# A mixture-of-experts router run inside the attention loop of a graph layer on one Trainium2 core

## What was changed

The router's work for chunks 0 to 13 is done inside `attend`, two chunks behind: while chunk c runs, the four engines of the core carry chunk c - 2 through transposes, scores, logits, picks, places and scatters. TensorE transposes and scores into accumulator banks 4, 5 and 7 at a chunk's first quad, ahead of that bank's products; logits and places go to columns of banks 0 and 1 that the products don't use. The reciprocal root and the slot arithmetic are on GpSimd, the latter with dependent small steps. `route` is left with two chunks. For room, the source rows are kept by head in five places instead of two whole sets, and are loaded by head. One adjacency conversion of each chunk moves from ScalarE to VectorE (`by_act`).

```diff
 CASTS = 8
 EARLY = 12
 COPIES = 8
-
-
-def load_src(sp, s_dram, ahead, c, H):
-
-    rows = s_dram.rearrange("(u h) n -> u h n", u=1)[:, :, c * CH:(c + 1) * CH].broadcast_to([P, H, CH])
-    sp.dma_start(ahead["src"][c % 2][:, :, :], rows).then_inc(ahead["src_loaded"][c % 2], 16)
+SEATS = 5
+LATE = 2
+BIG = 1e30
+ROOT_MAGIC = float(0x5f3759df)
+ROOT_STEPS = 4
+
+
+def seat(c, h, H):
+
+    return H * c + (0 if h == H - 1 else h + 1)
+
+
+def load_head(sp, s_dram, ahead, c, h, H):
+
+    at = seat(c, h, H)
+    row = s_dram[h:h + 1, c * CH:(c + 1) * CH].broadcast_to([P, CH])
+    sp.dma_start(ahead["src"][at % SEATS][:, :], row).then_inc(ahead["src_loaded"][at % SEATS], 16)
...
-            return Q % 8 == 4
+            return Q % QUADS == 8
...
+        def turned_rows(c):
+
+            return src_of(c + 1, LAST)
...
-                if q == QUADS - 1 and c + 2 < NC:
-                    sp.wait_ge(s_step, QUADS * (c + 1))
+                if q == 4 and 1 <= c < NC - 1:
+                    sp.wait_ge(s_step, QUADS * c)
+                    if c >= LATE:
+                        sp.wait_ge(s_rlgps, c - LATE + 1)
+                    load_head(sp, s_dram, ahead, c + 1, LAST, H)
+                if q == 12 and 1 <= c <= ROUTED:
+                    sp.wait_ge(s_out, 16 * c)
+                    if c >= 2:
+                        sp.wait_ge(s_rsc2, 16 * TILES * (c - 1))
+                    for b in range(2):
+                        sp.dma_start(rows[:, 2 * b:2 * b + 2, 0:D], x1_v[c - 1, :, b]).then_inc(s_rx, 16)
+                if q == QUADS - 1 and c + 1 < NC:
                     sp.wait_ge(s_cmp, QUADS * (c + 1))
-                    load_src(sp, s_dram, ahead, c + 2, H)
+                    load_head(sp, s_dram, ahead, c + 1, 0, H)
+                    for h in range(1, LAST):
+                        sp.wait_ge(s_head, (LAST - 1) * c + h)
+                        load_head(sp, s_dram, ahead, c + 1, h, H)
...
+            def root(r):
+
+                pool.wait_ge(s_raggr, r + 1)
+                done(ts(v[:, :], meanvar[:, :, 1], 1.0 + LN_EPS, LN_EPS * LN_EPS, ALU.mult, ALU.add))
+                done(ts(rstd[:, :].bitcast(U32), v[:, :].bitcast(U32), -0.5, ROOT_MAGIC, ALU.mult, ALU.add))
+                for n in range(ROOT_STEPS):
+                    done(tt(vyy[:, :], rstd[:, :], rstd[:, :], ALU.mult))
+                    done(tt(vyy[:, :], vyy[:, :], v[:, :], ALU.mult))
+                    done(ts(vyy[:, :], vyy[:, :], -0.5, 1.5, ALU.mult, ALU.add))
+                    last = tt(rstd[:, :], rstd[:, :], vyy[:, :], ALU.mult)
+                    if n < ROOT_STEPS - 1:
+                        done(last)
+                last.then_inc(s_rrstd, 1)
+
+            def scatter(k, landed):
+                for t in range(TILES):
+                    nc.gpsimd.indirect_dma_start(out=slots,
+                                                 out_offset=bass.IndirectOffsetOnAxis(slot[:, k, t:t + 1], 0),
+                                                 in_=rows[:, t, :], in_offset=None).then_inc(landed, 16)
+
+            def locate(r):
+
+                pool.wait_ge(s_rplc, r + 1)
+                done(tt(place[:, :, :], place[:, :, :], run[:, :].unsqueeze(1).broadcast_to([P, TILES + 1, NE]),
+                        ALU.add))
+                for k, chosen in enumerate((first, second)):
+                    done(tt(tmp[:, :, :], chosen[:, :, :], place[:, 0:TILES, :], ALU.mult))
+                    folded(slot_f[:, :], tmp)
+                    done(nc.gpsimd.tensor_copy(slot[:, k, :], slot_f[:, :]))
+                done(nc.gpsimd.iota(rows[:, :, D].bitcast(U32).rearrange("p (b q) -> p b q", b=2),
+                                    pattern=[[2 * P, 2], [1, 2]], base=CH * r, channel_multiplier=2))
+                nc.gpsimd.tensor_copy(run[:, :], place[:, TILES, :]).then_inc(s_rrun, 1)
+                pool.wait_ge(s_rrun, r + 1)
+                pool.wait_ge(s_rgate1, r + 1)
+                scatter(0, s_rsc1)
...
+            for Q in range(0, TOTAL, 2):
+                c, q = Q // QUADS, Q % QUADS
+                k = EARLY + Q * CASTS // QUADS
+                r = c - LATE
+                if k < NC * CASTS:
+                    pool.wait_ge(s_B, Q + 1)
+                    cast_rows(pool, adj, adj8, casts, k)
+                if r >= 0 and q == 6:
+                    locate(r)
+                if c and q == 8:
+                    add(c - 1)
+                if r >= 0 and q == 10:
+                    pool.wait_ge(s_rgate2, r + 1)
+                    scatter(1, s_rsc2)
+                if 1 <= c <= ROUTED and q == 14:
+                    root(c - 1)
+            add(NC - 1)
+            pool.wait_ge(s_rsc1, 16 * TILES * ROUTED)
+            pool.wait_ge(s_rsc2, 16 * TILES * ROUTED)
...
+            def steps_of(Q, h):
+
+                c, q = Q // QUADS, Q % QUADS
+                if q == 0:
+                    src_ready(act, c, h)
+                    act.sem_inc(s_carry, 1)
+                for jj in range(QT):
+                    last = nc.scalar.activation(step[Q % SETS][:, h, jj, :], src_of(c, h)[:, :], ACT.Sigmoid,
+                                                bias=dsharp[:, QT * q + jj, h:h + 1], scale=SHARP, saturate=False)
+                if h == LAST - 1:
+                    last.then_inc(s_step, 1)
+                elif q == QUADS - 1 and c + 1 < NC:
+                    last.then_inc(s_head, 1)
+
+            def row_turned(c, kd):
+
+                r = c - LATE
+                act.wait_ge(s_rxps, KD * r + kd + 1)
+                if kd == 0:
+                    act.wait_ge(s_step, QUADS * c)
+                else:
+                    act.wait_ge(s_rsps, KD * r + kd)
+                nc.scalar.activation(turned_rows(c)[:, :], acc[:, TURNED[kd], :], ACT.Identity,
+                                     bias=cols[:, KD + kd:KD + kd + 1], scale=cols[:, kd:kd + 1]).then_inc(s_rxT, 1)
+
+            def scored(c):
+
+                r = c - LATE
+                act.wait_ge(s_rsps, KD * (r + 1))
+                nc.scalar.activation(turned_rows(c)[0:NE, :], acc[0:NE, SCORED, :], ACT.Identity, bias=bcol[:, 0:1],
+                                     scale=1.0).then_inc(s_rscore, 1)
+
+            def logits_read(c):
+
+                r = c - LATE
+                act.wait_ge(s_rlgps, r + 1)
+                if r:
+                    act.wait_ge(s_rgap, r)
+                nc.scalar.activation(logits[:, :, :], acc[:, LOGITS, SPARE:SPARE + TILES * NE].rearrange(
+                    "p (t e) -> p t e", e=NE), ACT.Copy).then_inc(s_rlg, 1)
+
+            def places_read(c):
+
+                r = c - LATE
+                act.wait_ge(s_rpos, r + 1)
+                if r:
+                    act.wait_ge(s_rrun, r)
+                nc.scalar.activation(place[:, :, :], acc[:, PLACES, SPARE:SPARE + (TILES + 1) * NE].rearrange(
+                    "p (t e) -> p t e", e=NE), ACT.Copy).then_inc(s_rplc, 1)
+                act.wait_ge(s_rgap, r + 1)
+                nc.scalar.activation(rows[:, :, D + 1], gap[:, :], ACT.Sigmoid).then_inc(s_rgate1, 1)
+
+            def second_gates(c):
+
+                r = c - LATE
+                act.wait_ge(s_rsc1, 16 * TILES * (r + 1))
+                nc.scalar.activation(rows[:, :, D + 1], gap[:, :], ACT.Sigmoid, scale=-1.0).then_inc(s_rgate2, 1)
+
             def steps(Q):
 
                 c, q = Q // QUADS, Q % QUADS
+                routing = c >= LATE
                 if Q >= SETS:
                     act.wait_ge(s_used, Q - SETS + 1)
-                if q == 0:
-                    act.wait_ge(s_src[c % 2], 16 * (c // 2) + 16)
                 act.sem_inc(s_carry, 1)
-                for jj in range(QT):
-                    for h in range(LAST):
-                        last = nc.scalar.activation(step[Q % SETS][:, h, jj, :], src[c % 2][:, h, :], ACT.Sigmoid,
-                                                    bias=dsharp[:, QT * q + jj, h:h + 1], scale=SHARP,
-                                                    saturate=False)
-                last.then_inc(s_step, 1)
+                if routing and q == 2:
+                    row_turned(c, 0)
+                steps_of(Q, 0)
+                if routing and q == 2:
+                    row_turned(c, 1)
+                elif routing and q == 3:
+                    logits_read(c)
+                elif routing and q == 6:
+                    places_read(c)
+                elif routing and q == 10:
+                    second_gates(c)
+                steps_of(Q, 1)
+                if routing and q == 2:
+                    scored(c)
+                steps_of(Q, 2)
...
+            chosen_steps = 0
+
+            def done(instruction):
+                nonlocal chosen_steps
+                chosen_steps += 1
+                instruction.then_inc(s_rd, 1)
+                dve.wait_ge(s_rd, chosen_steps)
+
+            three = [P, TILES, NE]
+            vt = nc.vector.tensor_tensor
+
```

(230 more changed lines are left out.)

94 lines of the change are left out of this document (55 added, 39 removed).

## What the kernel has to compute

```python
# x: 8192 x 256, adj: 8192 x 8192 (int32 0/1), 4 heads of 64, 8 experts, 2 per token
xt = einsum('ni,hio->hno', layernorm(x), W)
src, dst = xt @ a[:, :64], xt @ a[:, 64:]                  # per head and node
e = leaky_relu(src[:, :, None] + dst[:, None, :], 0.2)
e = where(adj > 0, e, -inf)
x = x + einsum('hij,hjf->hif', softmax(e, axis=2), xt)     # attention
xn = layernorm(x) * gamma + beta
logits = xn @ Wr + br                                      # router: 256 -> 8
top_vals, top_idx = top_k(logits, 2)
w = softmax(top_vals)
x = x + sum over the 2 chosen experts of w * (gelu(xn @ W1[e] + b1[e]) @ W2[e] + b2[e])
```

## Baseline

| | |
|---|---|
| time, median of 3 runs | 2937.03 us (2936.48 to 2939.43) |
| the profiled execution: time, span | 2941.23 us, 2939.5 us |
| busy: TensorE, VectorE, ScalarE, GpSimd | 2630.0, 2504.3, 2423.1, 560.3 us |
| first weight load of the experts that is on the chain of waits | starts at 2424.47 us |

### Profiler output for the unedited kernel

How to read it: one execution, slowest core, us unless ns; L and a number is a source line. 1 busy time by engine, 2 the same in 40 slices (tenths; PEclk the granted TensorE clock), 3 DMA queues, 4 the chain that set the end, 5 groups by cost and what they waited for, 6 DMA issues and landing times. The chain is left out here.

```text
span 2939.5 us, 101694 instructions
## 1 busy us (share of the span) xinstructions
PE 2630.0 (89%) x44926; PEld 2473.2 (84%) x44926; DVE 2504.3 (85%) x3205; ACT 2423.1 (82%) x3931; POOL 560.3 (19%) x458
## 2 busy tenths in 40 slices
PE   7869999999999999999999999999965509999997
PEld 3669999999999999999999999999952208888886
DVE  6989989999999999989999999999964417777775
ACT  6499999999999999999999999999943305566554
POOL 0000000000000000000000000000003663656565
PEclk9989999999999999999999999999986659999999
DMA  6858667675766667666575666662222347877863
GB/s 148 108 102 159 90 92 89 82 85 76 96 78 80 82 83 95 72 82 81 80 96 67 89 81 83 80 87 37 46 62 91 111 153 179 179 177 176 182 163 86
DMA packets 416092, 300.13 MB, mean 102 GB/s; under 512 B 306428, under 2 KB 376452, under 8 KB 407108
## 3 DMA queue, kind: packets, MB, share of 16 engines
q0 software_dynamic: 43200, 109.24, 31.6%
q1 hardware_dynamic: 372452, 184.39, 29.8%
HBM read 385.01 MB, written 129.30 MB: 175 GB/s over the span
## 5 line engine op out<-in xcount | busy, mean ns | idle before, releaser
L687 ACT ACTIVATE g_step<-src,dsharp 128x512 fp8e4<-128x512 f32 x3072 | 1895.2, 713 | 11.9 <-PE g_acc L844 10.4
L844 PE MATMUL g_acc<-V,g_B 128*128 128x130 f16 (+1 forms) x20480 | 1009.1, 210 | 65.9 <-DVE g_B L751 39.6
L844 PEld LDWEIGHTS g_acc<-V,g_B 128*128 128x128 fp8e4 x20480 | 973.4, 97 | 76.7 <-issue 76.3
L844 PE MATMUL g_acc<-V,g_step 128*128 128x130 f16 (+1 forms) x20480 | 1003.3, 209 | 20.7 <-issue 20.3
L844 PEld LDWEIGHTS g_acc<-V,g_step 128*128 128x128 fp8e4 x20480 | 969.8, 97 | 23.4 <-issue 23.1
L751 DVE TENSOR_TENSOR g_B<-g_step,g_A 128x2048 uint32<-128x2048 uint32 x256 | 584.3, 2283 | 17.0 <-ACT g_A L698 7.3
L757 DVE TENSOR_TENSOR g_step<-g_B,g_A 128x2048 uint32<-128x2048 uint32 x256 | 584.3, 2282 | 1.1
L730 DVE TENSOR_SCALAR g_step<-src,ndst 128x512 fp8e4<-128x512 f32 x1024 | 427.0, 478 | 30.5 <-PE g_acc L844 28.9
L59 POOL DMA_DIRECT2D adj_scratch<-in_adj x128 | 116.7, 913 | 1740.7 <-DVE g_B L751 1671.5
L1400 POOL DMA_INDIRECT out<-e_y,e_rows x156 | 294.3, 1886 | 218.6 <-ACT e_y L1437 162.9
L741 DVE TENSOR_SCALAR g_A<-raw 128x2048 fp8e4<-128x2048 fp8e5 x224 | 272.6, 1217 | 0.0
(11 more groups left out here) (173 smaller groups left out, 1857.3 us busy)
## 6 DMA issues: line engine op xcount, KB each, us to landing
adj_scratch<-in_adj POOLq DMA_DIRECT2D x128, 512.0 KB, 8.8
e_rows<-slot_scratch SPq DMA_DIRECT2D x39, 516.0 KB, 4.1
e_w1raw<-in_L_ffn_W SPq DMA_DIRECT2D x39, 512.0 KB, 5.2
e_w2raw<-in_L_ffn_W SPq DMA_DIRECT2D x39, 512.0 KB, 4.4
src<-src_scratch SPq DMA_DIRECT2D x16, 1024.0 KB, 11.3
p_xin<-in_x SPq DMA_DIRECT2D x16, 512.0 KB, 3.4
out<-g_sums POOLq DMA_DIRECT2D x16, 512.0 KB, 11.6
r_xs<-out SPq DMA_DIRECT2D x16, 512.0 KB, 4.2
```

Of the source, the lines that this page charges most:

```text
L687: last = nc.scalar.activation(step[Q % SETS][:, h, jj, :], src[c % 2][:, h, :], ACT.Sigmoid, bias=dsharp[:, QT * q + jj, h:h + 1], scale=S ...
L844: last = nc.tensor.matmul(acc[:, bank, at:at + hi - lo], mask[:, h, jj, t * P:(t + 1) * P], rows[:, lo:hi], start=(q == 0 and jj == 0 and ...
```

## On the chip

The kernel now needs 6.8% more time.

The changed kernel takes 3139.04 us (3134.4 to 3142.87, 4 runs) against 2937.43 us in the same runs: a ratio of 1.0683, 95% interval 1.0669 to 1.0698. It is 202 us slower.

A forecast was written before the change was run, and what follows sets the result against it. The prediction took ScalarE to set attention's pace and GpSimd's scatters the router after it. From 2937 us it subtracted 165 for removed router work and added 90 inside attention: 2862 us, range 2820 to 2920.

The forecast's parts named there:

- ScalarE sets the pace of attention: Middle of attention: ScalarE busy 396.75 of 400 us, TensorE and VectorE with only about 4 and 6 us room a chunk.
- The router behind attention shrinks by about 165 us: Router after attention: fourteen of sixteen chunks removed, 141 us of scatter issuing and gaps plus 25 us before the first scatter.
- The added work, ScalarE's net 1 us a chunk and the rest: Each of fourteen attention chunks: ScalarE +1 us net, VectorE about 8 us against 6 of room, TensorE 6 us.
- A stall of 3 to 4 us a chunk: TensorE's first bank of a chunk waits for bank 5's drain behind VectorE's second mask pass; ScalarE shares the 3 to 4 us.
- Together some 6.5 us a chunk, 90 us in all.: Attention: added work and stall together lengthen each of fourteen chunks by some 6.5 us, 90 us in all.
- The strongest way to the other side: Attention: GpSimd's eighteen root steps exceed 2 us each, VectorE waits some 25 us a chunk, near 3210 us; slower, chance 0.11.

## Looking back

### Why the prediction was wrong

It said 2862 us (2820 to 2920), faster; the kernel took 3139, slower by 202.

- **ScalarE sets the pace of attention.** Right. It was busy 396.75 of 400 us in the middle of attention before and 327.83 after, and no other engine was busy for more than 337. What lengthened the chunk are waits, in its stream or passed on to it: its own waits for first scatters, source rows, transposes and scores come to 22 us a chunk.
- **The router behind attention shrinks by about 165 us.** Right, and a little short: from the last drained bank to the first expert weights it took 253.8 us before and 78.3 after, 175.5 less. (That this leaves 65 us does not follow from the figures used for it: 124.3 of issuing, 36.9 of gaps and 61.7 before the first scatter are 222.9, less 165 is 58.)
- **The added work, ScalarE's net 1 us a chunk and the rest.** No contradiction. ScalarE's seven small instructions took 0.78 twice, 0.66, 0.17, 0.18, 0.20 and 0.21 us, 2.98 together, as estimated, and one conversion of 1.99 us left it. VectorE's additions came to 7.5 us a chunk for an estimate of 8, TensorE's to 6.0 for 6.
- **A stall of 3 to 4 us a chunk, since the transposes wait for bank 5 behind VectorE's second mask pass.** Right in kind, and in size for what ScalarE shares of it. TensorE itself stood there 13.6 us a chunk, ScalarE 3.3. With the drain's order changed so that banks 4 and 5 come first, the kernel that already had the other waits removed got 54 us shorter, 3.8 us for each of 14 chunks.
- **"Together some 6.5 us a chunk, 90 us in all."** This is the step that failed. Attention grew by 367.9 us, on average 26 us for each of the 14 chunks, because the sum priced busy time and one stall, and left out two dependences that the diff puts on the path.
  - *The source rows.* The prediction gave them no price. Five places for four heads mean that a chunk's first row can be asked for only when the last compare of the chunk before has freed its place. Even then its request stood in the queue of SyncE, which issues the loads, behind an adjacency transpose: in the changed kernel it left 4.6 to 5.5 us after the place was free and landed 8.7 us (median) after that. What a request ahead of the transpose would give back was not run. In the kernel before, the smaller set of places alone cost 101 us (3041 against 2940 us); in the changed kernel, loading no new rows gave back 94 us (3045 against 3139 us).
  - *The round trip of the router's rows.* They have one buffer, which must be scattered twice before it is loaded again, with steps of four engines in a fixed order between. Its slow part is GpSimd's slot arithmetic, 16 us beside VectorE's passes (1.7 us on VectorE). It showed as ScalarE's 130 us of waiting for the first scatters. Moving that wait to GpSimd gave back 16 us, since VectorE then waited 124 us for the reload. Taking the cause away did more: with the arithmetic on VectorE the kernel with that wait moved and without reloads of source rows fell from 3039 to 2966 us, and with the second scatters sooner to 2946.
- **The strongest way to the other side: GpSimd's root steps of over 2 us each, VectorE waiting 25 us in every chunk.** The mechanism was right, the place wrong: the kernel came out nearer to its 3210 us than to the forecast, but not this way. The steps are slowed by VectorE's passes, but at the root the delay ends itself: two of the eighteen steps took 2.07 and 5.84 us, then VectorE waits and the rest run at 0.2 us. The wait is 3.8 us a chunk, 52.8 in all, which the sum put at nothing. The slot arithmetic has no such release, as VectorE goes on with its masks.

**Main cause:** the router saved 175.5 us behind attention and cost 367.9 us inside it, most of it waiting. The forecast was 277 us too low; the two dependences that it left out account for 194 of them. In order of removal: the reloads of source rows 94 us (3139 to 3045, one execution), the router rows' round trip through GpSimd's slowed steps 100 us (3045 to 2946), and the wait for drained banks 54 us (2946 to 2892). With the three removed the kernel was 1.5% faster than the one before. (In those three kernels masks are written from stale source rows, the same number of them.) Of the rest, 116.7 us of attention's growth or 8.3 us a chunk, the trace shows 3.8 us of VectorE's wait for the root and 4.0 us of ScalarE's for transposes and score; these were not taken away singly.

### What to carry to other kernels

When work is woven into a loop whose pace one engine sets at 99%, price its dependences before its busy time: for every wait put into that engine's stream, and for every buffer made smaller, ask when the thing waited for is issued, what stands ahead of it in the queue that issues it, how long it takes to land, and what must be over first. A wait taken out of one engine's queue comes back in the next one's if the round trip behind it is unchanged: shorten the trip. Small steps on GpSimd beside VectorE's two-input passes are to be priced by those passes, not by their size: here 13 steps took 16 us.

### What the runs showed of the hardware

In attention of the changed kernel GpSimd's small steps took 0.14 to 0.20 us beside an idle VectorE and, as a rule, 0.28 to 0.34 us beside its one-tensor compare of 512 columns. Of 58 that began during a mask pass with two inputs, 57 took 1.7 us or more, 2.1 at the median. The 26 that began less than 0.3 us before the end of a compare, with such a pass next, took 5.84 to 5.86 us. Those slowed ended within 0.14 us after the end of a VectorE instruction. The issue of a scatter stretched likewise from 0.97 to 6.80 us. The Trainium skill, SBUF — State Buffer, "SBUF: two separate sides", has GpSimd and VectorE share one pair of ports as an exclusive lock, which a VectorE instruction with two SBUF inputs holds against a GpSimd instruction that reads SBUF. The trace agrees for these steps; and it shows more, since in 5.86 us a cast was not let in between three VectorE instructions that followed each other without a gap.

TensorE paid for the waits a second time. The windows view of the changed kernel (the clock is the third figure from the end) around one chunk's end:

```profile
1020.00:1034.00 14.00, 13.83 (x297) 13.68 (x294) 14.00 (x14) 7.04 (x12) 9.60 (x6) 1.00 0.62 84
...
1049.00:1053.00 4.00, 0.00 (x0) 0.00 (x0) 3.37 (x6) 2.48 (x9) 0.00 (x0) 0.50 0.95 125
1053.00:1066.00 13.00, 12.32 (x174) 10.36 (x175) 9.05 (x17) 9.46 (x15) 0.00 (x0) 0.83 0.11 25
```

Having idled for 13.3 us, it was granted 0.50 of the full clock, 1.2 GHz, and the transposes that came next took 424 ns on average; in the kernel with the reloads, the slow arithmetic and the old drain order removed (2891.92 us) TensorE idled there for 4.1 us in one chunk, the granted clock over the two microseconds of the transposes was 0.87, and over the whole run they took 353. For eight transposes that is 0.6 us a chunk.
